# A routed feed-forward block on one core: the last four chunks with separate product banks, an earlier down product and a split last chunk

## The chip, the cores and the metric

The kernel runs on one core of one Trainium2 chip. The metric is device time in microseconds of one execution. The kernel before was run three times (median 62.89 us, 62.8 to 64.32); a further execution was recorded by the profiler.

## What is computed

The block has eight sequences of 128 tokens with 128 features, in float32. First a gated cross attention updates `x`; then a feed-forward part with one shared expert (hidden width 512) and 16 routed experts (hidden width 128), of which every token uses two:

```python
x = x + jnp.tanh(g_xattn[0]) * attention(ctx, ctx, layernorm(x))
n = layernorm(x)
shared = (silu(n @ shared_w1) * (n @ shared_w2)) @ shared_w3
scores = sigmoid(n @ router_w)
top_idx = top_k(scores + expert_bias, 2)
routed = sum over experts e of gate[e] * (silu(n @ w1[e]) * (n @ w2[e])) @ w3[e]
x = x + jnp.tanh(g_ffn[0]) * (shared + routed)
```

The kernel does not compute all 16 experts for all tokens. It picks the two most used experts and computes them for all tokens ("dense" experts); of the remaining pairs of a sequence and an expert, those that occur at all get one of eight places. A branch at the end of each engine's program covers inputs with more than eight such pairs; with these inputs it is not taken.

## The kernel before

The instruction streams of the engines are written out by hand, one function per engine, with semaphores between them. Nothing is scheduled by a planner: the order in the source is the order on each engine.

The feed-forward part is cut into 28 chunks of 256 columns. Chunks 0 to 15 belong to the shared expert, 16 to 19 to the first dense expert (`FIRST`), 20 to 23 to the eight places, two in each (`PLACED`), and 24 to 27 to the second dense expert (`SECOND`; one chunk for two sequences, `G` is 4). Each chunk k goes through the same five steps:

- **up**, TensorE: two products of 256 columns, the gate side (`w1`, L833) into columns 0 to 255 and the other side (`w2`, L834) into columns 256 to 511 of one PSUM bank. The second one raises `up_done`. A float32 product is recorded as two passes, so one product shows as two weight loads and two matmuls.
- **silu**, ScalarE (L426): waits for `up_done`, reads the first half of the bank.
- **share**, VectorE (L611): multiplies silu's result by the second half of the bank into `hid` and raises `hid_ready`.
- **down**, TensorE (`dense_down`, L860; `place_down`, L987): one product for each of the two sequences, with `hid` as the weights that are loaded, into a bank of `Y_BANK`; the last raises `down_done`. Four weight loads and four matmuls in the records.
- **add**, VectorE: `add_first` (L629) and `add_places` (L723) add the result, scaled by the token's gate, into `acc`; `add_second` (L639) writes `final` instead and raises `final_ready`.

The banks and the tiles `silu_t` and `hid` are used in turn, three of each, which is what the waits with `k - 2` are for. Two banks (`SUM_BANK`) collect the shared expert; VectorE has read them before chunk 18.

In the last stage TensorE's order is: up(24), place down(22), up(25), place down(23), up(26), down(24), up(27), down(25), down(26), down(27) (L996 to L1009). VectorE's order is: the two adds of a place chunk, then share of a chunk two later (L727 to L729), up to share(25); then final(24), share(26), share(27), final(25), final(26), final(27), two instructions in each final (L730 to L735).

SyncE stores the outputs: it waits for `final_ready` and issues one transfer of 128 KB for each pair of sequences (L274), four in all.

Of the kernel before, what the change touches and what calls it, by code (L numbers as in the profile page):

```python
# [9 lines left out]
ALU = mybir.AluOpType  # L10
# [3 lines left out]
P = 128  # L14


def flamingo_block(
# [13 lines left out]
    B, S, D = x.shape  # L31
# [3 lines left out]
    G = B // 2  # L35
# [7 lines left out]
    PLACED = FIRST + G  # L43
    SECOND = PLACED + PLACES // 2
    CHUNKS = SECOND + G
    assert S == P and D == P and B == 8 and E == 16

    UP_BANK = (7, 6, 1)
    SUM_BANK = (4, 3)
    Y_BANK = (5, 0, 2)  # L50

    with ExitStack() as stack:
        def sb(name, shape, dt=F32):
            return stack.enter_context(nc.sbuf_tensor(name, shape, dt))

        def sem(name):
            return stack.enter_context(nc.semaphore(name))

        bank = [stack.enter_context(nc.psum_tensor(f"bank{i}", [P, 512], F32)) for i in range(8)]
# [53 lines left out]
        x2nT = sb("x2nT", [P, B + 1, S])  # L113
# [29 lines left out]
        silu_t = sb("silu_t", [P, 3, 256])  # L143
        hid = sb("hid", [P, 3, 256])
        acc = sb("acc", [P, B + 1, D])
        final = sb("final", [P, B, D])
# [67 lines left out]
        places_ready = sem("places_ready")  # L214
        count_ready = sem("count_ready")
        up_done = sem("up_done")
        silu_ready = sem("silu_ready")
        hid_ready = sem("hid_ready")
        down_done = sem("down_done")
# [14 lines left out]
        def twos(g):  # L234
            return slice(2 * g, 2 * g + 2)
# [139 lines left out]
        def _(act):  # L375
# [40 lines left out]
            def squash(src):  # L416
                act.wait_ge(logits_done, 1)
                nc.scalar.activation(th[:, :, :].rearrange("p (g b) e -> p g b e", b=2),
                                     src[:, 0:256].rearrange("p (b g e) -> p g b e", b=2, g=G)[:, :, :, 0:E], ACT.Tanh, scale=0.5)\
                    .then_inc(th_ready, 1)  # L420

            def silu(k):
                act.wait_ge(up_done, k + 1)
                if k >= 3:
                    act.wait_ge(hid_ready, k - 2)
                nc.scalar.activation(silu_t[:, k % 3, :], bank[UP_BANK[k % 3]][:, 0:256], ACT.Silu).then_inc(silu_ready, 1)  # L426
# [30 lines left out]
            silu(0)  # L457
            copy_probs(3, bank[4])
            silu(1)
            silu(2)  # L460
            silu(3)
# [9 lines left out]
            squash(bank[0])  # L471
            for k in range(9, CHUNKS):
                silu(k)
# [11 lines left out]
        def _(dve):  # L485
# [120 lines left out]

            def share(k):
                dve.wait_ge(silu_ready, k + 1)
                if k >= 3:
                    dve.wait_ge(down_done, k - 2)  # L610
                nc.vector.tensor_tensor(hid[:, k % 3, :], silu_t[:, k % 3, :], bank[UP_BANK[k % 3]][:, 256:512], ALU.mult)\  # L611
                    .then_inc(hid_ready, 1)

# [9 lines left out]
            def add_first(g):  # L623
# [3 lines left out]
                for i in range(2):  # L627
                    b = 2 * g + i
                    nc.vector.scalar_tensor_tensor(acc[:, b, :], bank[Y_BANK[k % 3]][:, i * D:(i + 1) * D], dense_gate[:, b:b + 1], acc[:, b, :],  # L629
                                                   ALU.mult, ALU.add).then_inc(acc_ready, 1)  # L630
                acc_steps[0] += 2

            def add_second(g):
                k = SECOND + g
                dve.wait_ge(down_done, k + 1)
                dve.wait_ge(acc_ready, acc_steps[0])
                for i in range(2):
                    b = 2 * g + i
                    last = nc.vector.scalar_tensor_tensor(final[:, b, :], bank[Y_BANK[k % 3]][:, i * D:(i + 1) * D],  # L639
                                                          dense_gate[:, B + b:B + b + 1], acc[:, b, :], ALU.mult, ALU.add)  # L640
                last.then_inc(final_ready, 1)

# [73 lines left out]
            def add_places(q):  # L716
                k = PLACED + q
                dve.wait_ge(down_done, k + 1)
                for i in range(2):
                    j = 2 * q + i  # L720
                    dve.wait_ge(acc_ready, acc_steps[0])
                    place = acc_flat[:, bass.ds(block_at[j], D)]
                    nc.vector.scalar_tensor_tensor(place, bank[Y_BANK[k % 3]][:, i * D:(i + 1) * D], gates[:, bass.ds(gate_at[j], 1)], place,  # L723
                                                   ALU.mult, ALU.add).then_inc(acc_ready, 1)
# [3 lines left out]
                add_places(q)  # L728
                share(PLACED + 2 + q)  # L729
            for g in range(G):  # L730
                if g == 1:
                    share(SECOND + 3)
                add_second(g)
                if g == 0:
                    share(SECOND + 2)  # L735

            pairs = dve.value_load(pair_count[0:1, 0:1], min_val=0, max_val=B * E)
            with dve.If(pairs > PLACES):
# [5 lines left out]
                for k in range(2 * E):  # L744
# [8 lines left out]
                    for b in range(4 * t, 4 * t + 4):  # L753
                        last = nc.vector.scalar_tensor_tensor(final[:, b, :], bank[5][:, (b % 4) * D:(b % 4 + 1) * D], left_gates[:, b, e:e + 1],
                                                              final[:, b, :], ALU.mult, ALU.add)
# [3 lines left out]
        def _(pe):  # L759
# [69 lines left out]
            def up(k, w1, w2, g):  # L829
                if k >= 3:  # L830
                    pe.wait_ge(hid_ready, k - 2)
                dst = bank[UP_BANK[k % 3]]
                nc.tensor.matmul(dst[:, 0:256], w1, x2nT[:, twos(g), :], start=True, stop=True)  # L833
                nc.tensor.matmul(dst[:, 256:512], w2, x2nT[:, twos(g), :], start=True, stop=True).then_inc(up_done, 1)  # L834

            def share_up(k):
# [14 lines left out]
            def dense_up(n, g):  # L851
                pe.wait_ge(w_loaded[n], 16)
                up((FIRST, SECOND)[n] + g, tile_w[:, n, 0:P], tile_w[:, n, P:2 * P], g)

            def dense_down(n, g):
                k = (FIRST, SECOND)[n] + g
                pe.wait_ge(hid_ready, k + 1)
                dst = bank[Y_BANK[k % 3]]
                for i in range(2):
                    last = nc.tensor.matmul(dst[:, i * D:(i + 1) * D], hid[:, k % 3, i * P:(i + 1) * P], tile_w[:, n, 2 * P:3 * P],  # L860
                                            start=True, stop=True)
                last.then_inc(down_done, 1)

            keep_busy(8, 4)
            pe.wait_ge(params_loaded, 16)
# [80 lines left out]
            for i in range(TOP):  # L946
                last = nc.tensor.matmul(bank[5][:, 0:B * E], ones_bf[:, :], onehot[:, i, :, :].rearrange("p b e -> p (b e)"),
                                        start=(i == 0), stop=(i == TOP - 1))
# [32 lines left out]
            def place_down(q):  # L981
                k = PLACED + q
                pe.wait_ge(hid_ready, k + 1)
                pe.wait_ge(acc_ready, 2 + 2 * (G + q - 2))
                dst = bank[Y_BANK[k % 3]]
                for i in range(2):
# [13 lines left out]
                    dense_up(1, q + 2 - PLACES // 2)  # L1000
                place_down(q)
            for g in range(G):
                if g + 2 < G:
                    dense_up(1, g + 2)
                if g < 3:
                    pe.wait_ge(acc_ready, 2 + 2 * (G + PLACES // 2 + g - 2))
                else:
                    pe.wait_ge(final_ready, 1)
                dense_down(1, g)  # L1009

            pairs = pe.value_load(pair_count[0:1, 0:1], min_val=0, max_val=B * E)
            with pe.If(pairs > PLACES):
                pe.wait_ge(final_ready, G)
                for k in range(2 * E):
# [11 lines left out]
                    for i in range(4):  # L1026
                        last = nc.tensor.matmul(bank[5][:, i * D:(i + 1) * D], rest_hid[:, i * P:(i + 1) * P], w[:, 2 * P:3 * P], start=True, stop=True)
# [41 lines left out]
```

## Time and profile before

| what | value |
|---|---|
| three runs | 62.8, 62.89, 64.32 us (median 62.89) |
| the profiled execution | 62.33 us |
| its span, first to last instruction | 60.5 us |
| instructions | 1245 |
| PE busy | 55.1 us, 91% |
| VectorE (DVE) busy | 40.4 us, 67% |
| ScalarE (ACT) busy | 23.8 us, 39% |
| granted TensorE clock | 1.00 |

The profile comes from one execution. Its rows give times in microseconds from the span's start. PE is TensorE's matmuls, PEld its weight loads, which overlap the matmuls, DVE is VectorE, ACT is ScalarE and SP is SyncE. L639 is line 639 of the kernel. The ends of matmuls are modelled. 1.83 us of the execution's time lie outside the span.

### The profile page before, as it was taken

The page shows a single profiled execution, that of the slowest core. Times are in us where ns is not written, and L with a number is a line of the kernel's source. Part 1 is how long each engine was busy: PE and PEld are TensorE (multiplying, and loading weights), DVE is VectorE, ACT ScalarE, POOL GpSimd, SP SyncE. Part 2 cuts the span into 40 slices and gives each one's busy share as a digit, 9 for nine tenths or more (in the row PEclk, how much of TensorE's full clock was granted, in tenths as well). Part 3 has the DMA queues.
Part 4 walks back from the last instruction along what each step waited for, and adds up shares of the span by engine and source line. Part 5 has one row for each costly group of instructions (what it writes and reads, how often), then busy time and mean ns, then how long its engine had stood idle before and what let it go on. Part 6 is the DMA issues. An engine that isn't in the chain of part 4 may idle for free.

```text
span 60.5 us, 1245 instructions
## 1 busy us (share of the span) xinstructions
PE 55.1 (91%) x357; PEld 47.8 (79%) x357; DVE 40.4 (67%) x170; ACT 23.8 (39%) x72; POOL 19.3 (32%) x43
## 2 busy tenths in 40 slices
PE   4997999999999999999999999999999999999200
PEld 1355899788989899984999999999999999898100
DVE  0038999999866976222599789944876647887700
ACT  0523758859896313345323023322223332222000
POOL 4604089989029789910110450000000000000000
PEclk9999999999999999999999999999999999999999
DMA  0799981000000000000000006399840000002260
GB/s 0 159 281 299 334 330 41 0 0 0 0 16 0 0 0 0 0 0 5 0 0 0 11 0 203 115 293 254 275 161 0 0 0 16 0 0 87 77 188 11
DMA packets 5256, 4.77 MB, mean 79 GB/s; under 512 B 384, under 2 KB 5120, under 8 KB 5248
## 3 DMA queue, kind: packets, MB, share of 16 engines
q1 hardware_dynamic: 4816, 4.33, 23.1%
q10 hardware_dynamic: 432, 0.35, 2.5%
q8 instruction: 4, 0.07, 0.5%
q14 instruction: 4, 0.03, 0.2%
HBM read 4.15 MB, written 0.52 MB: 77 GB/s over the span
## 4 chain that ended last, share of the span: by engine, by line
PE 75%; DVE 16%; issue 2%; ACT 1%; DVEq 0%
PE bank L833 17%; PE bank L834 17%; PE bank L847 12%; PE bank L764 6%; PE bank L860 4%; DVE xn L513 3%; PE bank L977 3%; PE bank L987 3%; PE bank L978 3%; DVE stats L497 3%; DVE final L639 2%; PE bank L805 2%; DVE mean_var L501 2%; PE bank L811 1%; DVE var_eps L504 1%
## 5 line engine op out<-in xcount | busy, mean ns | idle before, releaser
L426 ACT ACTIVATE silu_t<-bank 128x256 f32<-128x256 f32 x28 | 10.8, 385 | 23.5 <-PE bank L834 19.7
L611 DVE TENSOR_TENSOR hid<-silu_t,bank 128x256 f32<-128x256 f32 x28 | 11.5, 415 | 7.6 <-ACT silu_t L426 4.1
L847 PEld LDWEIGHTS bank<-shared_sb,hid 128*128 128x128 f32 x64 | 9.4, 191 | 1.1 <-issue 0.4
L847 PE MATMUL bank<-shared_sb,hid 128*128 128x128 f32 x64 | 9.8, 277 | 0.0
L833 PE MATMUL bank<-x2nT,shared_sb 128*128 128x256 f32 x32 | 9.6, 383 | 0.0
L834 PE MATMUL bank<-x2nT,shared_sb 128*128 128x256 f32 x32 | 9.5, 379 | 0.0
L834 PEld LDWEIGHTS bank<-x2nT,shared_sb 128*128 128x128 f32 x32 | 6.1, 190 | 0.8
L860 PE MATMUL bank<-tile_w,hid 128*128 128x128 f32 x32 | 4.8, 279 | 0.1
L833 PEld LDWEIGHTS bank<-x2nT,shared_sb 128*128 128x128 f32 x32 | 4.8, 191 | 0.1
L860 PEld LDWEIGHTS bank<-tile_w,hid 128*128 128x128 f32 x32 | 4.5, 191 | 0.5 <-issue 0.2
L326 POOL TENSOR_SCALAR x2n<-x,mean_var,rstd 128x128 f32<-128x128 f32 x6 | 4.7, 800 | 0.3
L833 PE MATMUL bank<-x2nT,tile_w 128*128 128x256 f32 x16 | 4.8, 380 | 0.0
L834 PE MATMUL bank<-x2nT,tile_w 128*128 128x256 f32 x16 | 4.8, 379 | 0.0
L497 DVE BATCH_NORM_STATS2 stats<-x_sb 128x6 f32<-128x128 f32 x8 | 1.9, 284 | 4.1 <-DMA x_sb<-in_x_dram 4.1
L764 PE MATMUL bank<-const-bfloat16-1.0 128*128 128x512 bf16 x8 | 3.6, 625 | 0.8 <-PEq L1041 0.8
L311 POOL TENSOR_TENSOR rstd<-var_eps,neg_half 128x2 f32<-128x2 f32 x4 | 2.8, 702 | 4.5 <-DVE var_eps L504 4.3
L723 DVE SCALAR_TENSOR_TENSOR acc<-bank,gates,acc 128x128 f32 x8 | 2.8, 349 | 1.8 <-PE bank L987 0.9
L321 POOL TENSOR_TENSOR rstd<-var_eps,neg_half 128x2 f32<-128x2 f32 x4 | 2.9, 716 | 3.3 <-DVE var_eps L504 3.3
L629 DVE SCALAR_TENSOR_TENSOR acc<-bank,dense_gate,acc 128x128 f32<-128x128 f32 x8 | 2.4, 347 | 1.4 <-PE bank L860 1.4
L401 ACT ACTIVATE probs<-bank,neg_max 128x128 f32<-128x128 f32 x8 | 2.9, 366 | 1.4 <-DVE neg_max L530 1.4
L834 PEld LDWEIGHTS bank<-x2nT,tile_w 128*128 128x128 f32 x16 | 3.0, 190 | 0.4
L977 PE MATMUL bank<-x2nT,tile_w 128*128 x16 | 3.1, 275 | 0.0
(117 smaller groups left out, 100.8 us busy)
## 6 DMA issues: line engine op xcount, KB each, us to landing
tile_w<-in_routed_w_dram SPq DMA_DIRECT2D x10, 192.0 KB, 3.5
shared_sb<-in_shared_w_dram SPq DMA_DIRECT2D x1, 768.0 KB, 6.4
out_dram<-final SPq DMA_DIRECT2D x4, 128.0 KB, 2.1
x_sb<-in_x_dram SPq DMA_DIRECT2D x2, 128.0 KB, 3.9
ctx_sb<-in_ctx_dram SPq DMA_DIRECT2D x2, 128.0 KB, 3.9
x_sb<-in_x_dram SPq DMA_DIRECT2D x1, 256.0 KB, 4.6
ctx_sb<-in_ctx_dram SPq DMA_DIRECT2D x1, 256.0 KB, 4.9
params<-in_attn_params_dram ACTq DMA_DIRECT2D x1, 201.0 KB, 3.0
```

The source lines that it names most:

```text
L321: pool.tensor_tensor(rstd[:, 1, twos(g)], var_eps[:, 1, twos(g)], neg_half[:, :], ALU.pow).then_inc(rstd2_ready, 1)
L326: pool.tensor_scalar(x2n[:, b, :], x2[:, b, :], mean_var[:, 1, b, 0:1], rstd[:, 1, b:b + 1], ALU.subtract, ALU.mult).then_inc(x2n_ready[g], 1)
L401: nc.scalar.activation(probs[:, b, :], src[:, i * S:(i + 1) * S], ACT.Exp, bias=neg_max[:, b:b + 1], accum_out=row_sum[:, b:b + 1]).then_i ...
L426: nc.scalar.activation(silu_t[:, k % 3, :], bank[UP_BANK[k % 3]][:, 0:256], ACT.Silu).then_inc(silu_ready, 1)
L497: nc.vector.bn_stats(stats[:, n, b, :], src[:, b, :]).then_inc(stats_step, 1)
L611: nc.vector.tensor_tensor(hid[:, k % 3, :], silu_t[:, k % 3, :], bank[UP_BANK[k % 3]][:, 256:512], ALU.mult)\
L764: nc.tensor.matmul(bank[spare][:, :], ones[:, 0:P], ones, start=True, stop=True)
L833: nc.tensor.matmul(dst[:, 0:256], w1, x2nT[:, twos(g), :], start=True, stop=True)
L834: nc.tensor.matmul(dst[:, 256:512], w2, x2nT[:, twos(g), :], start=True, stop=True).then_inc(up_done, 1)
L847: last = nc.tensor.matmul(dst[:, c * P:(c + 1) * P], hid[:, k % 3, i * P:(i + 1) * P], w3s[:, j, :], start=(j == 0 and c == 0), stop=(j == ...
L860: last = nc.tensor.matmul(dst[:, i * D:(i + 1) * D], hid[:, k % 3, i * P:(i + 1) * P], tile_w[:, n, 2 * P:3 * P], start=True, stop=True)
L977: nc.tensor.matmul(dst[:, i * P:(i + 1) * P], tile_w[:, DENSE + j, 0:P], xt, start=True, stop=True)
```

## The change

- Chunks from `SPLIT` = 26 on put the second up product into a bank of its own (`SIDE_BANK`, the two banks that collected the shared expert). Their first product raises `gate_side_done`, and silu waits for that one alone; share waits for silu and for `up_done`.
- TensorE issues down(24) before up(26) and down(25) before up(27). The order becomes: place down(23), down(24), up(26), down(25), up(27), down(26), down(27).
- VectorE's order becomes: final(24), share(26), final(25), share(27), final(26), final(27).
- For chunk 27 share is two instructions of 128 columns, each of which raises `hid_ready`; each of the two down products waits for its own half, goes into a bank of its own (`LAST_BANK`) and raises `down_done`; each of the two final instructions waits for its own product. In `add_second` the wait for `down_done` now stands ahead of each instruction.

```diff
@@ -43,11 +43,14 @@
     PLACED = FIRST + G
     SECOND = PLACED + PLACES // 2
     CHUNKS = SECOND + G
+    SPLIT = CHUNKS - 2
     assert S == P and D == P and B == 8 and E == 16
 
     UP_BANK = (7, 6, 1)
     SUM_BANK = (4, 3)
     Y_BANK = (5, 0, 2)
+    SIDE_BANK = (4, 3)
+    LAST_BANK = (Y_BANK[(CHUNKS - 1) % 3], UP_BANK[(CHUNKS - 3) % 3])
 
     with ExitStack() as stack:
         def sb(name, shape, dt=F32):
@@ -214,6 +217,7 @@
         places_ready = sem("places_ready")
         count_ready = sem("count_ready")
         up_done = sem("up_done")
+        gate_side_done = sem("gate_side_done")
         silu_ready = sem("silu_ready")
         hid_ready = sem("hid_ready")
         down_done = sem("down_done")
@@ -420,7 +424,10 @@
                     .then_inc(th_ready, 1)
 
             def silu(k):
-                act.wait_ge(up_done, k + 1)
+                if k < SPLIT:
+                    act.wait_ge(up_done, k + 1)
+                else:
+                    act.wait_ge(gate_side_done, k - SPLIT + 1)
                 if k >= 3:
                     act.wait_ge(hid_ready, k - 2)
                 nc.scalar.activation(silu_t[:, k % 3, :], bank[UP_BANK[k % 3]][:, 0:256], ACT.Silu).then_inc(silu_ready, 1)
@@ -606,8 +613,19 @@
 
             def share(k):
                 dve.wait_ge(silu_ready, k + 1)
+                if k >= SPLIT:
+                    dve.wait_ge(up_done, k + 1)
                 if k >= 3:
                     dve.wait_ge(down_done, k - 2)
+                if k == CHUNKS - 1:
+                    for i in range(2):
+                        nc.vector.tensor_tensor(hid[:, k % 3, i * P:(i + 1) * P], silu_t[:, k % 3, i * P:(i + 1) * P],
+                                                bank[SIDE_BANK[k - SPLIT]][:, i * P:(i + 1) * P], ALU.mult).then_inc(hid_ready, 1)
+                    return
+                if k >= SPLIT:
+                    nc.vector.tensor_tensor(hid[:, k % 3, :], silu_t[:, k % 3, :], bank[SIDE_BANK[k - SPLIT]][:, 0:256], ALU.mult)\
+                        .then_inc(hid_ready, 1)
+                    return
                 nc.vector.tensor_tensor(hid[:, k % 3, :], silu_t[:, k % 3, :], bank[UP_BANK[k % 3]][:, 256:512], ALU.mult)\
                     .then_inc(hid_ready, 1)
 
@@ -632,11 +650,15 @@
 
             def add_second(g):
                 k = SECOND + g
-                dve.wait_ge(down_done, k + 1)
                 dve.wait_ge(acc_ready, acc_steps[0])
                 for i in range(2):
+                    if g < G - 1:
+                        dve.wait_ge(down_done, k + 1)
+                    else:
+                        dve.wait_ge(down_done, k + 1 + i)
                     b = 2 * g + i
-                    last = nc.vector.scalar_tensor_tensor(final[:, b, :], bank[Y_BANK[k % 3]][:, i * D:(i + 1) * D],
+                    src = bank[LAST_BANK[i] if k == CHUNKS - 1 else Y_BANK[k % 3]]
+                    last = nc.vector.scalar_tensor_tensor(final[:, b, :], src[:, i * D:(i + 1) * D],
                                                           dense_gate[:, B + b:B + b + 1], acc[:, b, :], ALU.mult, ALU.add)
                 last.then_inc(final_ready, 1)
 
@@ -728,11 +750,9 @@
                 add_places(q)
                 share(PLACED + 2 + q)
             for g in range(G):
-                if g == 1:
-                    share(SECOND + 3)
                 add_second(g)
-                if g == 0:
-                    share(SECOND + 2)
+                if g + 2 < G:
+                    share(SECOND + 2 + g)
 
             pairs = dve.value_load(pair_count[0:1, 0:1], min_val=0, max_val=B * E)
             with dve.If(pairs > PLACES):
@@ -830,7 +850,11 @@
                 if k >= 3:
                     pe.wait_ge(hid_ready, k - 2)
                 dst = bank[UP_BANK[k % 3]]
-                nc.tensor.matmul(dst[:, 0:256], w1, x2nT[:, twos(g), :], start=True, stop=True)
+                first = nc.tensor.matmul(dst[:, 0:256], w1, x2nT[:, twos(g), :], start=True, stop=True)
+                if k >= SPLIT:
+                    first.then_inc(gate_side_done, 1)
+                    nc.tensor.matmul(bank[SIDE_BANK[k - SPLIT]][:, 0:256], w2, x2nT[:, twos(g), :], start=True, stop=True).then_inc(up_done, 1)
+                    return
                 nc.tensor.matmul(dst[:, 256:512], w2, x2nT[:, twos(g), :], start=True, stop=True).then_inc(up_done, 1)
 
             def share_up(k):
@@ -854,12 +878,13 @@
 
             def dense_down(n, g):
                 k = (FIRST, SECOND)[n] + g
-                pe.wait_ge(hid_ready, k + 1)
-                dst = bank[Y_BANK[k % 3]]
-                for i in range(2):
+                for i in range(2):
+                    dst = bank[LAST_BANK[i] if k == CHUNKS - 1 else Y_BANK[k % 3]]
+                    pe.wait_ge(hid_ready, k + 1 + (i if k == CHUNKS - 1 else 0))
                     last = nc.tensor.matmul(dst[:, i * D:(i + 1) * D], hid[:, k % 3, i * P:(i + 1) * P], tile_w[:, n, 2 * P:3 * P],
                                             start=True, stop=True)
-                last.then_inc(down_done, 1)
+                    if i == 1 or k == CHUNKS - 1:
+                        last.then_inc(down_done, 1)
 
             keep_busy(8, 4)
             pe.wait_ge(params_loaded, 16)
@@ -1000,13 +1025,13 @@
                     dense_up(1, q + 2 - PLACES // 2)
                 place_down(q)
             for g in range(G):
-                if g + 2 < G:
-                    dense_up(1, g + 2)
                 if g < 3:
                     pe.wait_ge(acc_ready, 2 + 2 * (G + PLACES // 2 + g - 2))
                 else:
                     pe.wait_ge(final_ready, 1)
                 dense_down(1, g)
+                if g + 2 < G:
+                    dense_up(1, g + 2)
 
             pairs = pe.value_load(pair_count[0:1, 0:1], min_val=0, max_val=B * E)
             with pe.If(pairs > PLACES):
```

## Rows read from the trace of the kernel before

**Rows 1.** The page, its chain that ended last: shares by engine.

```profile
PE 75%; DVE 16%; issue 2%; ACT 1%; DVEq 0%
```

**Rows 2.** The chain of waits, its end: start us, us, engine, tile, line.

```profile
54.22 0.45 PE bank L834 x2
...
54.69 0.39 ACT silu_t L426
...
55.11 0.04 DVE hid L611
...
56.72 0.37 DVE final L639 x2
```

**Rows 3.** Timeline of PE, the last stage: start us, us, line, operation.

```profile
51.87 0.61 PE L987 MATMUL bank<-tile_w,hid 128*128 128x128 f32 x4
52.31 0.60 PE L833 MATMUL bank<-x2nT,tile_w 128*128 128x256 f32 x2
...
53.18 0.61 PE L860 MATMUL bank<-tile_w,hid 128*128 128x128 f32 x4
53.62 0.60 PE L833 MATMUL bank<-x2nT,tile_w 128*128 128x256 f32 x2
54.06 0.59 PE L834 MATMUL bank<-x2nT,tile_w 128*128 128x256 f32 x2
54.49 1.87 PE L860 MATMUL bank<-tile_w,hid 128*128 128x128 f32 x12
```

**Rows 4.** Timeline of the weight loads, the last one; in brackets idle before it.

```profile
55.64 0.52 PEld L860 LDWEIGHTS bank<-tile_w,hid 128*128 128x128 f32 x4 [0.24 <-issue]
```

**Rows 5.** Timeline of DVE, the last stage; in brackets idle before and its releaser.

```profile
52.38 0.41 DVE L611 TENSOR_TENSOR hid<-silu_t,bank 128x256 f32<-128x256 f32 x1
...
53.21 0.35 DVE L723 SCALAR_TENSOR_TENSOR acc<-bank,gates,acc 128x128 f32 x1 [0.16 <-DVE acc L723]
53.48 0.41 DVE L611 TENSOR_TENSOR hid<-silu_t,bank 128x256 f32<-128x256 f32 x1
53.83 0.61 DVE L639 SCALAR_TENSOR_TENSOR final<-bank,dense_gate,acc 128x128 f32<-128x128 f32 x2
54.35 0.41 DVE L611 TENSOR_TENSOR hid<-silu_t,bank 128x256 f32<-128x256 f32 x1
55.11 0.42 DVE L611 TENSOR_TENSOR hid<-silu_t,bank 128x256 f32<-128x256 f32 x1 [0.34 <-ACT silu_t L426]
55.45 1.64 DVE L639 SCALAR_TENSOR_TENSOR final<-bank,dense_gate,acc 128x128 f32<-128x128 f32 x6
```

**Rows 6.** Groups of DVE by shape: busy us, mean ns, then idle before.

```profile
L611 DVE TENSOR_TENSOR hid<-silu_t,bank 128x256 f32<-128x256 f32 x28 | 11.5, 415 | 7.6 <-ACT silu_t L426 4.1 <-PE bank L847 3.3
...
L591 DVE TENSOR_TENSOR pair_key<-pair_used,sparse 128x128 f32<-128x128 f32 x1 | 0.3, 293 | 0.0
```

**Rows 7.** Timeline of SP's queue: the output transfers' issues.

```profile
54.47 0.40 SPq L274 DMA_DIRECT2D out_dram<-final  x1
...
56.08 0.40 SPq L274 DMA_DIRECT2D out_dram<-final  x1
...
56.60 0.93 SPq L274 DMA_DIRECT2D out_dram<-final  x2
```

**Rows 8.** Windows: length, five engines' busy us, PE clock, DMA share, GB/s.

```profile
56.50:57.00 0.50, 0.00 (x0) 0.00 (x0) 0.50 (x3) 0.00 (x0) 0.00 (x0) 1.00 0.01 2
57.00:57.50 0.50, 0.00 (x0) 0.00 (x0) 0.09 (x1) 0.00 (x0) 0.00 (x0) 1.00 0.89 246
...
59.20:59.40 0.20, 0.00 (x0) 0.00 (x0) 0.00 (x0) 0.00 (x0) 0.00 (x0) 1.00 0.08 23
```

**Rows 9.** DMA views: second output, then 57.5 to 58.75; us to landing last.

```profile
out_dram<-final SPq DMA_DIRECT2D x1, 128.0 KB, 1.9
...
q8 instruction: 1, 0.02, 5.9%
...
out_dram<-final SPq DMA_DIRECT2D x1, 128.0 KB, 3.0
```

## The prediction

> **What bounds the kernel now.** I read the chain of waits first. By share it is a TensorE kernel (PE 75%, DVE 16%) [rows 1], but a change to the last chunks is paid by the end of the chain: it leaves PE when the last up product ends, goes through silu(27) and hid(27), and then stays on DVE until the last final instruction [rows 2]. The number in brackets is the chunk: the second dense expert owns 24 to 27.
>
> Then the timelines of the end, one engine at a time. PE runs there without a gap: each up product takes 0.43 to 0.44 us from start to start and the four instructions of a down product 0.44 (53.18 to 53.62) [rows 3]. So a step later in PE's order is a step later in time. DVE also has no gap up to hid(26): hid(24) runs from 52.38 to 52.79, hid(25) from 53.48, final(24) from 53.83, hid(26) from 54.35; only hid(27) waits, 0.34 us, for silu. Behind it six final instructions follow each other, 1.64 us in all, to 57.09 [rows 5]. They start (1.64 - 0.35) / 5 = 0.26 us apart. PE's last product ended at 54.49 + 1.87 = 56.36 [rows 3], well before the last two finals need it. So the tail is DVE's queue behind hid(27), not PE.
>
> Last, the output transfers. They are issued at 54.47, 56.08, 56.60 and 57.13 (the last is the second of the pair that ends at 57.53) [rows 7]. The second lands 1.9 us after its issue, the last 3.0 us [rows 9]. That is the largest single item at the end, so I looked at what holds it.
>
> **The change, part by part.** All against the profiled execution: 62.33 us, of which 60.5 are the span.
>
> *Down one chunk behind.* In the kernel before, PE does up(26) between the last place product and down(24), so that hid(24) has 0.87 us to be made. The change puts down(24) there at once. The place product ends at 51.87 + 0.61 = 52.48, and up(26) followed at 52.31 without a gap [rows 3]. hid(24), however, ends at 52.79 whatever PE does: all that DVE does before it belongs to chunks whose order isn't touched [rows 5]. What the wait costs is shown by hid(27), for which PE does wait now: hid ends at 55.11 + 0.42 = 55.53, the weight load starts at 55.64 after 0.24 us idle [rows 4], the product ends at 56.36. That is 0.83 us from the end of hid to the end of the down product. So down(24) ends at 52.79 + 0.83 = 53.62. Without the wait it would have ended at 52.48 + 0.44 = 52.92: **PE stands still for 0.7 us**. Everything in PE's queue behind it, up(26) first, is late by that. The wait falls away only if hid(24) comes earlier; no other work of PE stands there to cover it.
>
> From there I step along the ends, 0.43 for an up half, 0.45 for a down: gate side of 26 at 54.05, up(26) 54.48, down(25) 54.93 (hid(25) done at 53.89, no wait), gate side of 27 at 55.36, up(27) 55.79, down(26) 56.24. up(27) ended at 54.06 + 0.59 = 54.65 before, so the operand that DVE waits for comes **1.14 us later**: 0.7 of stall, 0.44 because down(25) now stands ahead of it.
>
> *Silu behind the first product, banks of their own.* silu(27) can start at 55.36 + 0.04 (it started at 54.69 after a product that ended at 54.65) and, at 0.39 us [rows 2], ends at 55.79, exactly when the second product ends. So it takes the silu off the chain: hid(27) starts at 55.79 + 0.04 = 55.83 instead of 55.11, 0.72 later and not 1.14. The separate banks cost no instruction.
>
> *Last chunk block by block.* hid(27) becomes two instructions of 128 columns. The trace has no such instruction with a PSUM operand. Nearest rows: a 128x128 product in SBUF at 293 ns and the 256-wide hid at 415 ns [rows 6]. For the start-to-start step the ends are 0.26 (a 128-wide final) and 0.35 (from hid(25) at 53.48 to final at 53.83); the lower end, 0.2, is an estimate from half of 0.35, since half the columns can't take less than half the step. I take 0.26, the row with equal width. Halves at 55.83 and 56.09, finals from 56.35. The two down halves: the first hid half ends at 56.12, PE needs 0.83 less two instructions of 0.11, so 56.73; the second 56.99.
>
> *DVE's order.* final(24) and hid(26) go as before, hid(26) at 54.52 behind up(26). final(25) now stands before hid(27): down(25) ends at 54.93, finals at 54.97 and 55.23, DVE free at 55.49. It then idles 0.34 us until 55.83. This is the gain of the change: two finals leave the tail, 2 x 0.26 = 0.52. Left behind hid(27) are four, at 56.35, 56.61, 56.87 and 57.13, the last ending at 57.48. Their sources (56.24, 56.73, 56.99) are there in time. Before: 57.09. **The last result is 0.39 us later**: + 0.72 (later hid) + 0.26 - 0.09 (two steps of 0.26 in place of one of 0.35) - 0.52 (two finals) = 0.37, the rest is rounding.
>
> *Waits added.* PE waits twice in down(27); the weight loads behind have nothing else to do. DVE waits once more in share and before each final. The bounds: nothing, as between the six finals, where two waits stand ahead of each pair and the 0.26 step doesn't show them [rows 5]; or 0.16 each, as where the second acc waits for the first [rows 5]. For four finals that is 0 to 0.64. I take 0, since what they wait for was set earlier. Here the Trainium skill, "VectorE: DVE Perf Modes", section "The DRAIN you can't avoid", speaks against one part: a semaphore between instructions costs nothing extra, the number of instructions is what counts. By it, the waits are 0 and the split of hid is a loss; the finals agree, the acc rows with their 0.16 don't.
>
> *The transfers.* In the 1.25 us from 57.5 one instruction-fetch packet took 5.9% of 16 engines, 0.059 x 16 x 1.25 = 1.18 us of a single one [rows 9]. The outputs start to move some 0.9 us after their issue (56.08; nothing until 57.0, then a share of 0.89) [rows 8], so this engine's parts of them queue behind the fetch: at 59.2 to 59.4 still 23 GB/s and a share of 0.08, about one engine [rows 8]. An output is 128 / 16 = 8 KB per engine, 0.36 us at that rate. The last landing less the 0.45 us that the second output needs from its last traffic (57.5) to landing (57.98) gives 59.68, so 0.98 us of backlog behind 58.7: some 2.7 outputs. In the changed kernel the second output is issued at about 55.6 and is gone before the fetch; the third goes at 57.0 and the last at 57.52. If the fetch moves with the program's end, two outputs queue behind it: 0.72, some 0.2 us less. The Trainium skill, "Runtime: NRT & Kernel Launch", section "Instruction fetch mechanics", says that blocks of 16 KiB are fetched and that a taken branch forces a fetch; the packet of 0.02 MB agrees. By it the fetch belongs to the branch at the program's end and moves with it, which is the sum here.
>
> **Sum**: + 0.39 - 0.2 = + 0.2 us: 62.53 for the profiled execution. The median of the runs shown, 62.89, lies 0.56 above it; what a measurement gives is the median, so 62.89 + 0.2 = **63.1 us**.
>
> **Rivals.**
> A, the fetch and the outputs miss each other. For: it takes only a shift of some 0.4 us between them, and DVE's program changes by a few instructions. Against: both hang on the end. The last output then lands 1.9 instead of 3.0 us after issue: + 0.39 - 1.1 = - 0.7, 62.2 us.
> B, no stall: hid(24) in time. Everything from up(26) is 0.7 earlier, hid(27) at 55.13, the last final at about 56.8, - 0.3 against before: 62.6. Against: DVE runs without idle time up to 52.38.
> C, the new waits on DVE decide the tail, 0.16 before each of the four last finals: + 0.64 on top, 63.7. For: the acc rows. It decides once a wait isn't set when DVE reaches it.
> D, slower by more than 2%: the stall costs TensorE its clock. The granted clock is 1.00 in every stretch read [rows 8], and the trace has no row at the lower level. At half of it (1.2 instead of 2.4 GHz) the steps from up(26) to down(26), 0.86 + 0.45 + 0.86 + 0.45 = 2.6 us, would double: 65.7. Against: the idle 0.24 us before the last down product left it at 1.00.
>
> **How the numbers follow.** Forecast 0.63 (its own range 62.8 to 63.4, from a step of 0.2 or 0.35 and a backlog of one or three outputs), A 0.15, B 0.06, C 0.13, D 0.03. The range holds A's centre and C's with some scatter of the runs shown: 62.2 to 63.9. A measurement of this kernel can tell about 2% from no change, 61.63 to 64.15. Faster by that: the far side of A, 0.03. Slower: D and the far side of C, 0.05. Within: 0.92.
>
> **What would show it.** Right: an idle PE of 0.6 to 0.7 us with its weight load waiting for hid near 52.3; up(27) ending near 55.8; silu(27) ending beside it; an idle DVE before hid(27) and four finals behind, ending near 57.5; the last output landing some 2.8 us after its issue. Wrong: no gap on PE (B), finals more than 0.3 apart (C), a clock below 1.00 (D), a last landing near 1.9 us (A).

## The result, and the profile after

| | kernel before | changed kernel |
|---|---|---|
| median of six runs | 63.12 us (62.62 to 64.32) | 64.39 us (63.31 to 65.12) |
| profiled execution | 62.33 us, span 60.5 | 63.45 us, span 61.6 |

The ratio is 1.0136 (95% interval 1.0085 to 1.0188); it leaves out executions more than 1.5% above the fastest of their kernel, which the medians contain. So **the change costs about 0.85 us**, where + 0.2 was forecast. That is less than the 2% that I had named as the smallest difference to be told, but clear of no change, and the median lies outside the range of 62.2 to 63.9.

In the profiled execution of the changed kernel the last stage begins 0.21 us later than in that of before: hid(24) starts at 52.59 instead of 52.38, with the same program ahead of it. In what follows "net" means with these 0.21 us taken off. Moments with two decimals that no row shows are starts of the trace's records; views of one line round them to one decimal.

The page of the changed kernel, its first line and the chain's shares by engine:

```profile
span 61.6 us, 1246 instructions
...
PE 69%; DVE 18%; issue 3%; ACT 1%; DVEq 1%
```

PE's share of the chain fell from 75 [rows 1] to 69% and DVE's rose from 16 to 18%. The timelines say where. PE of the changed kernel in the last stage, as in [rows 3]:

```profile
52.08 0.61 PE L1012 MATMUL bank<-tile_w,hid 128*128 128x128 f32 x4
53.15 0.68 PE L884 MATMUL bank<-tile_w,hid 128*128 128x128 f32 x4 [0.46 <-DVE hid L629]
53.67 0.60 PE L853 MATMUL bank<-x2nT,tile_w 128*128 128x256 f32 x2
54.10 0.59 PE L856 MATMUL bank<-x2nT,tile_w 128*128 128x256 f32 x2
54.53 0.61 PE L884 MATMUL bank<-tile_w,hid 128*128 128x128 f32 x4
54.98 0.60 PE L853 MATMUL bank<-x2nT,tile_w 128*128 128x256 f32 x2
55.41 0.59 PE L856 MATMUL bank<-x2nT,tile_w 128*128 128x256 f32 x2
55.84 1.38 PE L884 MATMUL bank<-tile_w,hid 128*128 128x128 f32 x8
```

Between the last place product (L1012) and down(24) (L884) there is now a gap that hid ends. The view gives 0.46 us between the busy spans; by starts, down(24) begins 53.15 - 52.08 = 1.07 behind the place product instead of 0.44, so 0.63 us are lost. up(27) ends at 55.41 + 0.59 = 56.00, net 1.14 later than before.

DVE in the same stretch, as in [rows 5]:

```profile
52.59 0.41 DVE L629 TENSOR_TENSOR hid<-silu_t,bank 128x256 f32<-128x256 f32 x1
...
53.69 0.41 DVE L629 TENSOR_TENSOR hid<-silu_t,bank 128x256 f32<-128x256 f32 x1
54.01 0.60 DVE L661 SCALAR_TENSOR_TENSOR final<-bank,dense_gate,acc 128x128 f32<-128x128 f32 x2
54.79 0.42 DVE L626 TENSOR_TENSOR hid<-silu_t,bank 128x256 f32<-128x256 f32 x1 [0.17 <-ACT silu_t L433]
55.25 0.61 DVE L661 SCALAR_TENSOR_TENSOR final<-bank,dense_gate,acc 128x128 f32<-128x128 f32 x2
56.10 0.48 DVE L622 TENSOR_TENSOR hid<-silu_t,bank 128x128 f32<-128x128 f32 x2 [0.24 <-ACT silu_t L433]
56.55 1.15 DVE L661 SCALAR_TENSOR_TENSOR final<-bank,dense_gate,acc 128x128 f32<-128x128 f32 x4
```

The last final ends at 56.55 + 1.15 = 57.70, net 57.49; before it was 57.09. That is 0.40 us later, and 0.39 was the forecast. Of the 0.85 us, then, less than half is in the last results. The rest lies behind them, where the chain of waits shows nothing: 61.6 - 57.7 = 3.9 us, before 3.4.

What happens there is in a view that I had not read: the instructions that the page doesn't count as busy, by line. TensorE's branch past the overflow part, in the kernel before and, in the second fence, in the changed one (duration in ns, start of the first and the last):

```profile
L1012 PEldq COMPARE_BRANCH  x1: 3507/3507/3507, 56.5 to 56.5; - x1
```

```profile
L1037 PEldq COMPARE_BRANCH  x1: 3545/3545/3545, 57.7 to 57.7; - x1
```

The branch takes 3.5 us and began 1.2 us later. VectorE's branch, before and after:

```profile
L738 DVEq COMPARE_BRANCH  x1: 72/72/72, 57.1 to 57.1; - x1
```

```profile
L758 DVEq COMPARE_BRANCH  x1: 72/72/72, 57.9 to 57.9; - x1
```

The same view, at the line of the program's end, of the kernel before and of the changed one, gives the first instruction of each of these engines behind its program:

```profile
L52 PEldq DRAIN  x1: 73/73/73, 60.0 to 60.0; - x1
L52 DVEq DRAIN  x1: 65/65/65, 60.1 to 60.1; - x1
L52 SPq DRAIN  x1: 7/7/7, 60.3 to 60.3; - x1
```

```profile
L55 DVEq DRAIN  x1: 57/57/57, 61.1 to 61.1; - x1
L55 SPq DRAIN  x1: 7/7/7, 61.2 to 61.2; - x1
L55 PEldq DRAIN  x1: 73/73/73, 61.3 to 61.3; - x1
```

Three tails end side by side: TensorE's branch, VectorE's (its branch is recorded at 57.07 with 0.07 us, but its next instruction runs 3.0 us later) and SyncE's wait for the last output. In the kernel before SyncE is the last of the three, in the changed one TensorE. The last output of the changed kernel, from issue to landing (3.0 us before, [rows 9]):

```profile
DMA to landing us min/median/max: 3.3/3.3/3.3
```

| us | before | changed | net |
|---|---|---|---|
| last final ends | 57.09 | 57.70 | + 0.40 |
| TensorE's branch starts | 56.48 | 57.69 | + 1.00 |
| VectorE's branch starts | 57.07 | 57.93 | + 0.65 |
| TensorE's code fetch starts | 57.56 | 58.69 | + 0.92 |
| last output issued | 57.11 | 57.73 | + 0.41 |
| last output lands after its issue | 3.0 | 3.3 | + 0.3 |
| TensorE's program ends (its DRAIN starts) | 60.05 | 61.30 | + 1.04 |
| VectorE's program ends | 60.07 | 61.11 | + 0.83 |
| SyncE's program ends | 60.26 | 61.20 | + 0.73 |

The last of the three moves from 60.26 to 61.30, net + 0.83: about what the change costs. TensorE's end stood 0.21 us ahead of SyncE's before, so not all of its 1.04 shows.

### The profile page after: what moved, and what is told of

It is laid out like the page before. It is cut to its first block, busy times and chain, and to the rows that moved or that the text cites. A ratio compares the mean times of both kernels' runs of the same rounds, so it can differ in the third digit from the quotient of the medians.

```text
span 61.6 us, 1246 instructions
## 1 busy us (share of the span) xinstructions
PE 55.2 (90%) x357; PEld 47.8 (78%) x357; DVE 40.8 (66%) x171; ACT 24.0 (39%) x72; POOL 19.3 (31%) x43
## 4 chain that ended last, share of the span: by engine, by line
PE 69%; DVE 18%; issue 3%; ACT 1%; DVEq 1%
PE bank L853 16%; PE bank L858 14%; PE bank L871 12%; PE bank L784 6%; PE bank L884 5%; DVE xn L520 3%; PE bank L1003 3%; PE bank L1002 3%; DVE stats L504 3%; PE bank L825 2%; DVE final L661 2%; DVE mean_var L508 1%; PE bank L831 1%; DVE acc L745 1%; ACT silu_t L433 1%
## 5 line engine op out<-in xcount | busy, mean ns | idle before, releaser
L629 DVE TENSOR_TENSOR hid<-silu_t,bank 128x256 f32<-128x256 f32 x26 | 10.6, 415 | 7.4 <-ACT silu_t L433 3.9
L853 PE MATMUL bank<-x2nT,shared_sb 128*128 128x256 f32 x32 | 9.6, 383 | 0.0
L884 PE MATMUL bank<-tile_w,hid 128*128 128x128 f32 x32 | 5.0, 279 | 0.5 <-DVE hid L629 0.5
L884 PEld LDWEIGHTS bank<-tile_w,hid 128*128 128x128 f32 x32 | 4.5, 191 | 1.1 <-DVE acc L745 0.6
L853 PEld LDWEIGHTS bank<-x2nT,shared_sb 128*128 128x128 f32 x32 | 4.8, 191 | 0.1
L853 PE MATMUL bank<-x2nT,tile_w 128*128 128x256 f32 x16 | 4.9, 387 | 0.0
L858 PE MATMUL bank<-x2nT,tile_w 128*128 128x256 f32 x12 | 3.6, 379 | 0.0
L1003 PE MATMUL bank<-x2nT,tile_w 128*128 x16 | 3.1, 275 | 0.0
L1002 PE MATMUL bank<-x2nT,tile_w 128*128 x16 | 3.1, 275 | 0.0
```

Of the source, the lines that this page charges most:

```text
L853: first = nc.tensor.matmul(dst[:, 0:256], w1, x2nT[:, twos(g), :], start=True, stop=True)
L1002: nc.tensor.matmul(dst[:, i * P:(i + 1) * P], tile_w[:, DENSE + j, 0:P], xt, start=True, stop=True)
L1003: last = nc.tensor.matmul(dst[:, (2 + i) * P:(3 + i) * P], tile_w[:, DENSE + j, P:2 * P], xt, start=True, stop=True)
```

## The experiments

Theory 1: TensorE's last branch with its fetch of code sets the end, so the change costs what that branch is later. Theory 2: the outputs' transfers queue behind each other, whatever TensorE does. Theory 3, in later expectations, is what is left of theory 2: the outputs' transfers alone set the end. All ratios are against the kernel before, run beside them.

### Without TensorE's branch

```diff
-            pairs = pe.value_load(pair_count[0:1, 0:1], min_val=0, max_val=B * E)
-            with pe.If(pairs > PLACES):
-                pe.wait_ge(final_ready, G)
-                ...
```

> The kernel before, with TensorE's part of the overflow branch left out (the value load of the pair count, the branch and the code behind it; with these inputs it is not taken). Theory 1 (TensorE's last branch, 3.5 us long, and its code fetch set the end): the span falls by about 1 us, to some 59.5, because TensorE ends at once and the last output lands about 1.9 us after its issue and not 3.0. Theory 2 (the four output transfers queue behind each other, whatever TensorE does): the last landing stays near 3.0 us and the time does not move. The last final instruction stays at 57.1 in both.

> The changed kernel with the same part of TensorE's program left out. Theory 1: 1.3 to 1.5 us faster than the changed kernel, and only 0.4 us slower than the kernel before with the same left out, which is what the last final instruction moved by; 62.5 to 62.8 us. Theory 2: no faster than the changed kernel, about 64 us, and still 0.8 us or more behind its counterpart.

Measured: 0.9962 (0.9925 to 1.0) for the kernel before and 1.0101 (1.0066 to 1.0136) for the changed one. Both are at most a little faster, far from 1 us, and they still stand 1.4% apart. Theory 1 had fallen in this form. The end view of the changed kernel without the branch shows why:

```profile
L55 PEldq DRAIN  x1: 627/627/627, 56.5 to 56.5; - x1
L55 SPq DRAIN  x1: 7/7/7, 59.8 to 59.8; - x1
L55 DVEq DRAIN  x1: 59/59/59, 60.9 to 60.9; - x1
```

TensorE is done at 56.5, and the last output, now landing 2.1 us after its issue, lets SyncE end at 59.8, so what theory 1 says of these two is nearly right; but VectorE comes 1.1 us behind them, 3.2 us after its own branch (57.76). Taking one tail away only uncovers the next. And VectorE's tail carries the loss by itself here: counted from hid(24) on, it ends 0.83 us later than in the kernel before without the branch. Theory 2 falls too, since the last landing did move.

### TensorE's branch later, no result later

```diff
+            pe.wait_ge(final_ready, G)
             pairs = pe.value_load(pair_count[0:1, 0:1], min_val=0, max_val=B * E)
```

> The kernel before with one wait added on TensorE, behind all its products: its pair count is loaded only when all final instructions are done. No result comes later. Theory 1: TensorE's branch starts at about 57.9 instead of 56.48, and the execution is 1.2 to 1.4 us longer, about as long as the changed kernel or a little more. Theory 2: the same time as the kernel before within 0.2 us.

Measured: 1.0182 (1.0134 to 1.0229), 1.15 us. The finals stand where they stood. End view of this kernel:

```profile
L52 SPq DRAIN  x1: 7/7/7, 59.8 to 59.8; - x1
L52 DVEq DRAIN  x1: 58/58/58, 60.0 to 60.0; - x1
L52 PEldq DRAIN  x1: 73/73/73, 61.5 to 61.5; - x1
```

A later branch on TensorE alone makes the kernel as slow as the change does. So this tail does set the end once it is the longest.

### VectorE's branch later

In the kernel before:

```diff
+            dve.wait_ge(final_ready, G)
             pairs = dve.value_load(pair_count[0:1, 0:1], min_val=0, max_val=B * E)
```

> The kernel before with one wait added on VectorE behind its last final: the pair count is loaded only when the finals are done. No result comes later. Theory 1: VectorE's branch starts near 57.8 instead of 57.07, its next instruction 3.0 us behind it, the span ends near 61.1: 0.5 to 0.7 us slower. If VectorE's tail were not one of the tails that set the end: no change.

Measured: 1.0038 (1.0008 to 1.0067), 0.24 us. In the profiled execution VectorE's branch starts at 57.89 and its next instruction at 60.82, 2.93 us behind; the span is 61.1. Counted from hid(24) on, VectorE's next instruction comes 0.66 us later than before, as expected; the cost is below what I expected. How much of the 0.24 is VectorE's alone is not shown: in this execution SyncE's wait ended only 0.06 us before it, with the last output landing 3.4 us after its issue, and TensorE's branch took 3.9 us.

### All branches gone

The load of the pair count, the branch and the code behind it are left out on TensorE, VectorE, ScalarE and SyncE, the four engines that have them (GpSimd has none); SyncE still waits for the four outputs. SyncE's edit; on the others the whole part goes as in the first experiment:

```diff
-            sp.wait_ge(count_ready, 1)
-            pairs = sp.value_load(pair_count[0:1, 0:1], min_val=0, max_val=B * E)
-            with sp.If(pairs > PLACES):
-                ...
-            with sp.Else():
-                sp.wait_ge(stored, 16 * G)
+            sp.wait_ge(stored, 16 * G)
```

> The kernel before with the overflow branch left out on all four engines that have it (load of the pair count, branch and the code behind it, not taken with these inputs). Theory 1, mended after the first four runs: three tails run side by side at the end, TensorE's branch (3.5 us), VectorE's branch (3.0 us until its next instruction) and the last output, and each of them alone is long enough to hide what the removal of another gives. With all branches gone the last output alone is left: issued at 57.1, landed about 2 us later, span 59.3 to 59.7, 0.8 to 1.1 us faster than the kernel before. Theory 3 (the outputs' transfers alone set the end): like the first run without TensorE's branch, 0.2 to 0.4 us faster.

> The changed kernel with the same left out on all four engines. Theory 1: the change then costs what the last final instruction is later, 0.3 to 0.5 us against its counterpart without branches, and not the 0.85 us that it costs with them; 1.2 to 1.5 us faster than the changed kernel. Theory 3: still 0.8 us or more behind its counterpart.

Measured: 0.9775 (0.9713 to 0.9837) and 0.9811 (0.9758 to 0.9864). The kernel before gains 1.4 us, the changed one about 2.0 (1.0136 - 0.9811 = 0.0325 of 62.7), both more than I expected, and the distance between them falls from 1.4% to 0.4%, 0.23 us. The two traces agree: from hid(24) on, the last final is 0.42 us later. The intervals reach some 0.35 us to each side of either ratio, so the 0.23 is rough: together they leave about - 0.3 to + 0.7 us, and 0.85 is outside of that. No instruction-fetch packet moves at the end of the changed kernel any more, and the outputs land after a median of 1.8 us (its transfers from 52 us on):

```profile
q1 hardware_dynamic: 1088, 0.52, 20.6%
issues: line engine op xcount, KB each, median us to landing
out_dram<-final SPq DMA_DIRECT2D x4, 128.0 KB, 1.8
```

So the slow landing goes with the fetches, and the fetches with the branches. Theory 1 in its mended form, three parallel tails, fits all of these runs: TensorE is the last where its branch comes late, VectorE where TensorE's branch is gone, and SyncE's wait for the output where all branches are.

### The order put back, and the order alone

In the first kernel TensorE's and VectorE's loops stand as before and the other parts of the change stay; in the second only the loops are changed. TensorE's part of the second edit (VectorE's goes with it):

```diff
             for g in range(G):
-                if g + 2 < G:
-                    dense_up(1, g + 2)
                 ...
                 dense_down(1, g)
+                if g + 2 < G:
+                    dense_up(1, g + 2)
```

> The changed kernel with the order of TensorE and VectorE put back (up two chunks ahead of down; share of chunk 27 ahead of final 25); silu behind the first product, banks of their own and the split last chunk stay. Both theories: no idle time of 0.7 us on TensorE, hid(27) starts at about 54.7, 0.4 earlier than before, the last final ends near 56.8. Theory 1: the end follows the branches; TensorE's stays near 56.4 because it stands behind the same products, VectorE's comes 0.2 after the last final, near 57.0: 0 to 0.3 us faster than the kernel before. If the order were not the cause of the loss, this kernel would still be 0.6 us or more slower than the kernel before.

> The kernel before with the new order on TensorE and VectorE alone: no banks of their own, silu behind both products, last chunk whole. Both the sum on record and theory 1: TensorE stands still 0.7 us ahead of down(24), hid(27) starts 1.1 us later than before, the last final ends 0.65 us later; by theory 1 TensorE's branch comes 1.1 us later too, so 1.0 to 1.2 us slower than the kernel before, at least as slow as the changed kernel. If the order were harmless and the banks or the split cost the time, this would be level with the kernel before.

Measured: 0.9991 (0.9912 to 1.007) with the order put back, 1.0168 (1.0113 to 1.0223) with the order alone. The order alone costs 1.05 us, as expected, and with it put back nothing is left that an interval of 0.5 us to each side can show: **the order is the whole loss**, as far as these runs can tell. TensorE's and VectorE's orders were moved together; what each would cost alone wasn't tried. That the banks, the early silu and the split give a little back (1.0168 to 1.0136) is within the intervals and not shown; without the new order they give nothing measurable. In the profiled execution with the order put back PE has no gap (it reached the last stage 1.56 us later than in the kernel before, so only distances count):

```profile
53.43 0.61 PE L1014 MATMUL bank<-tile_w,hid 128*128 128x128 f32 x4
53.88 0.60 PE L855 MATMUL bank<-x2nT,tile_w 128*128 128x256 f32 x2
54.31 0.59 PE L858 MATMUL bank<-x2nT,tile_w 128*128 128x256 f32 x2
54.74 0.61 PE L886 MATMUL bank<-tile_w,hid 128*128 128x128 f32 x4
```

The order alone has two gaps, one for hid(24) and one for hid(27), which silu and both products precede:

```profile
53.74 0.68 PE L858 MATMUL bank<-tile_w,hid 128*128 128x128 f32 x4 [0.46 <-DVE hid L611]
...
57.62 0.68 PE L858 MATMUL bank<-tile_w,hid 128*128 128x128 f32 x4 [0.58 <-DVE hid L611]
```

Its last finals then wait for TensorE, so the last one ends 1.06 us later than before (net of 0.81), not 0.65: I had forgotten that wait in this expectation.

### The branch earlier, and candidates

> The changed kernel with TensorE's value load of the pair count moved ahead of the last down product, so that the branch follows the last product directly. Theory 1: the branch starts 0.8 to 1.0 us earlier, near 56.7, and 0.6 to 1.0 us are saved: level with the kernel before. Theory 2: no change against the changed kernel.

> The kernel before with the loads of the pair count on TensorE, VectorE and SyncE moved ahead of the last products, the last share and the first store, so that each branch follows the engine's last instruction directly; the whole computation stays. Theory 1: TensorE's branch starts near 55.8 and VectorE's near 56.6 instead of 56.48 and 57.07; both tails end 0.5 us earlier and the output is left, 0.2 to 0.5 us faster than the kernel before. Theory 3: the same as the kernel before.

The edit on TensorE, in both; in the second VectorE's load moves ahead of share(27) and SyncE's ahead of the first store as well:

```diff
                 else:
+                    pairs = pe.value_load(pair_count[0:1, 0:1], min_val=0, max_val=B * E)
                     pe.wait_ge(final_ready, 1)
                 dense_down(1, g)
-
-            pairs = pe.value_load(pair_count[0:1, 0:1], min_val=0, max_val=B * E)
```

Measured: 1.0075 (1.0031 to 1.012) for the changed kernel, about half of what was expected, and 0.9936 (0.9882 to 0.9989) for the kernel before, 0.4 us faster, as expected. The branch did come early (56.61 and 55.67), and TensorE's tail is no longer the last. In the changed kernel VectorE's tail, whose branch still starts at 57.9, ends at 60.8 and SyncE's at 60.9; in the kernel before SyncE's ends at 60.3, 0.6 us behind TensorE's. Something new holds SyncE up in both, seen at the outputs' issue, SyncE's line in the first and in the second kernel (shortest, median and longest in ns):

```profile
L278 SPq DMA_DIRECT2D out_dram<-final x4: 372/399/1559, 54.6 to 57.7; - x4
```

```profile
L276 SPq DMA_DIRECT2D out_dram<-final x4: 399/402/1690, 54.3 to 57.0; - x4
```

In both the last issue falls into TensorE's fetch (57.63 to 58.89 around an issue at 57.71; 56.67 to 58.26 around one at 56.97) and takes 1.6 to 1.7 us instead of 0.4. I didn't test by itself that the fetch is what it waits for, but the traces point to it: SyncE has seven issues of more than 0.7 us in them, in six kernels, and each ends 0.37 to 0.41 us, about the length of an undisturbed issue, after such a 16 KB packet has ended. An issue inside a packet need not be slow, though: without TensorE's branch one at 56.15, in a packet from 56.08, took 0.40 us, and the next, at 56.67, took 0.76. What decides stays open.

Two candidates add banks of their own and the early silu, in the old order and without the split, to these loads; the second leaves TensorE's load where it was. The load on VectorE and the bank on TensorE:

```diff
                 if g == 1:
+                    pairs = dve.value_load(pair_count[0:1, 0:1], min_val=0, max_val=B * E)
                     share(SECOND + 3)
...
+                if k >= SPLIT:
+                    first.then_inc(gate_side_done, 1)
+                    nc.tensor.matmul(bank[SIDE_BANK[k - SPLIT]][:, 0:256], w2, ...).then_inc(up_done, 1)
+                    return
```

> A candidate: the kernel before with its own order, banks of their own and silu behind the first product for the last two chunks, no split, and the loads of the pair count moved forward on all three engines. The last final ends near 56.75. Theory 1: branches near 55.8 and 56.2; 0.4 to 0.7 us faster than the kernel before, unless the code fetch of TensorE's branch meets the issue of the last output, as in the two runs in which that branch came early, where that issue took 1.6 to 1.7 us: then 0.2 to 0.4.

> The same candidate with TensorE's load left where it was, so that its code fetch starts behind the last output's issue. Theory 1: VectorE's tail ends near 59.3, TensorE's near 60 as before; the outputs are issued 0.3 earlier and meet the fetch only in flight; 0.1 to 0.4 us faster than the kernel before. Which of the two candidates is better shows what the meeting costs.

Measured: 0.9928 (0.9868 to 0.9988), from only 3 of 11 executions, with a median of 63.36 above the 62.85 of before, so I don't count it; and 0.9989 (0.9947 to 1.0031), no change. Of the versions that keep the overflow part, one beats both kernels, the kernel before with early loads: by 0.4 us against the kernel before (0.1 to 0.7 by its interval).

## Why the prediction was wrong, point by point

- **The stall.** Right. Forecast 0.7 us; seen 0.63 at the start of down(24) and 0.7 at the start of up(26), since down(24)'s first product took longer than before; up(27) 1.14 us later, as worked out. One reading in it was wrong and did no harm: DVE is not without gaps up to hid(26), it is idle for 0.16 us before the second acc of a place chunk [rows 5].
- **Silu behind the first product.** Right: silu(27) runs from 55.61 to 55.99, beside the second product, and up(27) ends at 56.00. It no longer stands between up(27) and hid(27). Its line has the first product (L853) as what ended ScalarE's idle time:

```profile
55.61 0.38 ACT L433 ACTIVATE silu_t<-bank 128x256 f32<-128x256 f32 x1 [0.93 <-PE bank L853]
```

- **The split and DVE's order.** Right within 0.1: the halves are 0.20 apart (lower end of the bounds; 0.28 us each), DVE waits 0.24 before them, four finals are left, the last result 0.40 later for 0.39. Part of that closeness is luck: hid(27) came 0.06 later than worked out, and its halves follow each other 0.06 faster.
- **The waits added** cost no time between DVE's finals: four in 1.15 us, 0.27 apart. Nor is there a sign that they delay VectorE's branch: its load of the pair count starts 0.05 us after TensorE's last product ends, in the kernel before (56.41 and 56.36), in the changed one (57.27 and 57.22) and in the six other kernels with the load in this place and no wait added to it.
- **The transfers: the step that failed.** I wrote that the fetch "moves with the program's end" and put that end at the last final, + 0.39, with a smaller backlog, - 0.2. The fetch belongs to TensorE's branch, which stands behind TensorE's last product, and moved by 0.92; the last landing came 0.3 later after its issue instead of 0.2 earlier. (A small slip in that term: 57.98 - 57.5 is 0.48, not 0.45.) Worse, I treated the fetch only as a load on the transfers. The branch is also time in which the engine does not go on, and the ends of TensorE's and VectorE's programs had to be summed as paths of their own; the sum put them at nothing.
- **TensorE's path.** Its branch alone is 3.5 us, and the change makes it start 1.00 later: 0.74 because the load of the pair count starts later, behind the wait for hid(27), and 0.28 because this load took 0.60 us and not 0.32; the rest is rounding. My own steps already had TensorE's last product 0.63 later (56.99 for 56.36; the record has 0.65), and I made nothing of it. Why the load took longer stays open; in other kernels here it took 0.32 to 0.59. The load before and after:

```profile
L1011 PEldq TENSOR_LOAD <-pair_count x1: 321/321/321, 55.7 to 55.7; - x1
```

```profile
L1036 PEldq TENSOR_LOAD <-pair_count x1: 598/598/598, 56.6 to 56.6; - x1
```

- **VectorE's path.** It ends 0.83 later: 0.65 because its load follows TensorE's last product, which moved by as much, and 0.18 because the time from its branch to its next instruction is 3.18 us and not 3.00. Why that is longer stays open.
- **The branch and its fetch.** From TensorE's branch to its next instruction 3.5 us pass, with a packet of 1.17 us that starts 1.08 us after the branch. The Trainium skill, "Runtime: NRT & Kernel Launch", section "Instruction fetch mechanics", which I had cited for the packet, also says that a taken branch out of the fetched window must wait for the fetch before anything goes on. The trace agrees that nothing goes on before the packet has ended, and I had drawn only half of what stands there. The branch lasts 1.25 us beyond the packet, which no run here explains.
- **Rivals.** None was the one. A (fetch and outputs miss each other) went the other way; C was 0.01 us a step, 0.27 for 0.26; B (no stall) did not come, PE has the gap wherever the new order stands. D did not happen where it could cost: windows of the changed kernel (busy time of five engines, then PE's granted clock, DMA share, GB/s):

```profile
55.00:57.00 2.00, 1.92 (x14) 1.65 (x12) 1.72 (x7) 0.38 (x1) 0.00 (x0) 1.00 0.32 91
...
59.00:60.00 1.00, 0.00 (x0) 0.00 (x0) 0.00 (x0) 0.00 (x0) 0.00 (x0) 0.82 0.14 41
60.00:61.50 1.50, 0.00 (x0) 0.00 (x0) 0.00 (x0) 0.00 (x0) 0.00 (x0) 0.50 0.03 4
```

The clock is 1.00 through the stall and to the last product; it falls to 0.50, the level of 1.2 GHz, only when TensorE has no product left, which makes the page's mean 0.984 and delays no product.

## What to carry to other kernels

The chain that a profile follows ends at the last counted instruction; when the span goes on for microseconds behind it, list what each engine's queue does there, and sum each engine's program end as a path of its own. A wait that is moved ahead of other work on an engine delays not only its results but that engine's last branch, and the branch of an engine that waits for its last product. And before a down product is brought forward, look at when its operand can be there at the earliest: here VectorE set that time, and TensorE had been filling it with the next up product.

## What was not expected of the hardware

- A branch past some 32 unrolled steps costs TensorE 3.5 to 4.2 us and VectorE about 3 us until its next instruction, though VectorE's branch itself is recorded with 0.07 us. ScalarE's branch past 32 steps of one activation each is followed by its next instruction after 0.17 us, so it is not the number of steps alone.
- With all of these branches left out, the kernel before is 1.4 us faster and no fetch stands in the outputs' way. A shorter overflow part that gives that without leaving it out wasn't tried.
- The issue of an output on SyncE took 0.37 to 0.41 us in the kernel before and the changed one and 1.56 to 1.69 us in the two kernels with TensorE's early branch, whose fetch was under way; in the profiled execution with the order put back two issues, at 57.97 and 59.05, fell into fetches from 57.49 and 58.91 and took 1.03 and 1.71.
